# A fused Perceiver block on one core: another order of score units, maxima and passes on TensorE, and of the DMAs ahead of the loop

## Chip, cores, metric

One core of a Trainium2 chip runs the whole block in one launch. The metric is device time in microseconds, the median of several executions; lower is better.

## What is computed

The block is cross-attention, causal self-attention and a slot-routing feed-forward layer, each behind a layer norm and with a residual. Nearly all of the time goes to the cross-attention: 4 batches, 256 queries of width 256, 4096 keys of width 192, 16 heads of width 16.

```python
def _L0_xattn_ref(query, key_value, Wq, bq, Wk, bk, Wv, bv, Wo, bo):
    ...
    q = (query @ Wq + bq).reshape(B, Nq, H, D).transpose(0, 2, 1, 3)
    k = (key_value @ Wk + bk).reshape(B, Nkv, H, D).transpose(0, 2, 1, 3)
    v = (key_value @ Wv + bv).reshape(B, Nkv, H, D).transpose(0, 2, 1, 3)
    attn = jnp.einsum('bhqd,bhkd->bhqk', q, k) * scale
    attn = jnp.clip(attn, -CLAMP, CLAMP)
    attn = jax.nn.softmax(attn, axis=-1)
    ...
    x = jnp.einsum('bhqk,bhkd->bqhd', attn, v).reshape(B, Nq, Cq)
    return x @ Wo + bo
...
x = x + _L0_xattn_ref(_layernorm(x, axis=-1), ctx_768, ...)
x = x + _L0_attn_ref(_layernorm(x, axis=-1), ...)
x = x + _L0_ffn_ref(_layernorm(x, axis=-1), ...)
```

## The kernel before

**Tiles, units, groups.** The cross-attention is done in `NQ` = 16 tiles `q` of one batch and four heads. A tile has `UQ` = 64 units `t`; unit `n = 64 q + t`. A unit stands for two things: a block of scores of one head (two matmuls of 256 query columns against 128 keys each, `score_half`, L1794, into one bank of `st`), and, 76 units ahead (`AHEAD`), a maximum (one matmul of 512 key columns, `max_unit`, L1780, into a bank of the ring `mx0`, `mx1`, `misc`), from which DVE takes the row maximum (`reduce_unit`, L1218). The maxima of a tile must be known before its scores, since the softmax shift is put into the query operand. PE emits four units as one group, at `t % 4 == 0`; at the end of the group comes the burst of 8 value matmuls of the group before it (`values`, L1826, 16 in the trace, on all 128 rows and in four column strips).

**Row halves.** Scores and maxima of heads `j` = 0 and 2 lie on partitions 0 to 63 of keys and queries, those of heads 1 and 3 on 64 to 127. In the projections of later chunks of the context to keys and values (`passes`, L1740, into `kps`) passes 1 to 4 (`high`, `e` = 1) use partitions 64 to 127 and passes 5 to 9 (`low_`, `e` = 0) partitions 0 to 63; pass 5 waits for the semaphore `high_done` that pass 4 increments. A chunk takes two groups. Key jobs are chunks 20 to 63 and value jobs 17 to 63, so the groups of tiles 0 to 10 and six of tile 11 have passes. The heads of maxima run 0, 2, 1, 3 in a group (`head_of_max`).

**Scores to values.** ScalarE takes the exponential of each unit (L1026) in the order of `unit_at`. The three banks of `st` go round in the order of `st_users`; a unit waits until the exponential three places back is done (`st_free`). Once in a tile the ring also serves `turn_shift` (L1807), 9 small matmuls which turn the next tile's shift rows; the unit three places behind the shift waits for `shift_set` (ScalarE, L938) and for `flag_abs`, which DVE gives when it has read the flag (L1250).

**The shift chain.** `shift_step` puts one small step of the next tile's shift behind DVE's maximum of units 52, 53, and so on: rowmax (L1224), clamp (L1227), L1231, L1233, L1236, L1240, L1245 (its semaphore `m_3` lets `turn_shift` start), then at 60 the flag and at 61 its comparison.

**POOL** splits the new keys (L693, L695) and the context chunks (L743, L745) into two parts, in program order with the test of the flag at a tile's end; behind the test it increments `clip_done`, for which the first values burst of the tile waits. It also writes the ones columns of `v4`, the later half at the end of tile 1 (L806).

**SP** issues the DMAs in program order: key blocks of the ring `kst` (`load_block`, 12 slots), query tiles (`load_q`), context chunks (`load_parted`), the keys' and queries' way through scratch memory (`write_k`, `write_q`), and the low bound of the clipping (`write_low`, `read_low`, which waits until the written row has landed). Ahead of the loop it stands in this order: blocks 8 and 9, `load_q(1)`, chunk 20, blocks 10 and 11, `load_q(2)`, the halves of chunks 17 and 18, `write_k` 16 to 18, chunk 21, `write_k(19)`, `write_q` 1 to 3, two bias rows, small vectors in the loop, `write_low(0)`, `read_low(0)`, block 12.

The order of a group is written out by hand; it begins, with `some` the nine passes, so:

```python
if more: max_unit(n + AHEAD)
score_half(n + 1, 0); score_half(n + 1, 1)
score_half(n, 0); next(some, None); score_half(n, 1); next(some, None)
```

## Time and profile before

| | us |
|---|---|
| median of 3 runs | 1128.7 |
| lowest, highest | 1120.8, 1130.07 |
| the profiled execution | 1128.7 |
| its span, first to last instruction | 1126.9 |
| PE matmuls busy | 1037.6 (92%) |
| DVE busy | 826.1 (73%) |
| ScalarE busy | 718.4 (64%) |
| POOL busy | 378.5 (34%) |
| mean granted TensorE clock | 0.976 |

The busy time of PE includes matmuls that overlap in the pipeline and whose ends are modelled, so 92% does not say that PE is at its peak. The loop over the units takes from about 120 to 920 us; the stages behind it are not touched.

### The profile page before, as it was taken

Reading aid. Unit: us, or ns where it says so; the run is one execution under the profiler, and the core shown is the slowest. Engines: PE = TensorE matmul, PEld = TensorE weight load, DVE = VectorE, ACT = ScalarE, POOL = GpSimd, SP = SyncE. Lnnn points to the kernel's source line nnn. Section 1 sums busy time; section 2 is a strip of 40 time slices with the busy share of each in tenths; the row PEclk is TensorE's granted clock in tenths of the full one; section 3 lists DMA queues with packets and bytes.
Section 4 is the critical chain, followed back from the end, with each engine's and each line's share of the span. In section 5 each row is a group of like instructions: output and inputs, shape, how many; then the busy total and the mean of one; then the engine's idle time right before and its main releaser. Section 6 shows DMA issues by size and latency. Waiting matters only on the chain.

```text
span 1126.9 us, 29329 instructions
## 1 busy us (share of the span) xinstructions
PE 1037.6 (92%) x11489; PEld 710.5 (63%) x11489; DVE 826.1 (73%) x1520; ACT 718.4 (64%) x1413; POOL 378.5 (34%) x437
## 2 busy tenths in 40 slices
PE   7799789989999899999999999999999888978997
PEld 6677566666666676766667666655655455646655
DVE  7667778878787788888888888888888123692553
ACT  2222568878787778888888887777677554414342
POOL 5633534544544454445535442040000001103320
PEclk9999899999999999999999999999999699998999
DMA  7854765555556465655547464234541100000001
GB/s 219 239 167 106 219 180 160 166 153 155 160 146 188 133 176 149 184 152 165 168 137 202 142 178 133 71 96 125 154 114 35 48 2 1 1 1 2 3 1 38
DMA packets 120724, 137.24 MB, mean 122 GB/s; under 512 B 21351, under 2 KB 92906, under 8 KB 120554
## 3 DMA queue, kind: packets, MB, share of 16 engines
q1 hardware_dynamic: 115082, 128.86, 39.8%
q10 hardware_dynamic: 5472, 6.23, 2.1%
q8 instruction: 93, 1.52, 0.6%
q14 instruction: 77, 0.63, 0.2%
HBM read 97.20 MB, written 37.81 MB: 120 GB/s over the span
## 4 chain that ended last, share of the span: by engine, by line
PE 73%; DVE 16%; ACT 5%; issue 4%; DMA 1%; SPq 1%; ACTq 0%; POOLq 0%; DVEq 0%
PE acc L1826 21%; PE st L1794 12%; PE mx L1780 11%; PE kps L1740 8%; DVE mxp L1218 7%; PE misc L1780 5%; DVE free_k L1473 2%; ACT prob L1026 2%; PE st L1635 1%; PE mx L1776 1%; PE setB L2082 1%; ACT prob L1113 1%; PE st L1996 1%; PE mx L1630 1%; DVE spad L1240 1%
## 5 line engine op out<-in xcount | busy, mean ns | idle before, releaser
L1218 DVE TENSOR_REDUCE mxp<-mx 128x1 f32<-128x512 f32 x709 | 464.3, 682 | 95.6 <-PE mx L1780 67.5
L1026 ACT ACTIVATE prob<-st 128x512 f32<-128x512 f32 x704 | 377.7, 597 | 130.6 <-PE st L1794 129.8
L1794 PE MATMUL st<-qst,kst 51*128 51x256 f32 x2048 | 393.1, 297 | 16.5 <-DVE flagf L1250 8.1
L1794 PEld LDWEIGHTS st<-qst,kst 51*128 51x128 f32 x2048 | 308.8, 189 | 39.6 <-ACT prob L1026 12.7
L1780 PE MATMUL mx<-kst,qst 51*128 51x512 f32 x633 | 272.7, 455 | 9.5 <-DVE mxp L1218 6.6
L1218 DVE TENSOR_REDUCE mxp<-misc 128x1 f32<-128x512 f32 x315 | 214.8, 682 | 40.0 <-PE misc L1780 39.9
L1026 ACT ACTIVATE xn<-st 128x512 f32<-128x512 f32 x320 | 172.1, 597 | 50.8 <-PE st L1794 50.5
L1826 PE MATMUL acc<-prob,v_raw 128*17 128x256 f32 x2816 | 189.6, 387 | 4.8 <-ACT prob L1026 2.7
L1780 PEld LDWEIGHTS mx<-kst,qst 51*128 51x128 f32 x633 | 116.3, 186 | 87.4 <-issue 54.2
L1780 PE MATMUL misc<-kst,qst 51*128 51x512 f32 x315 | 143.0, 454 | 9.7 <-DMA kst<-kscr 4.8
L1740 PE MATMUL kps<-w_hi,ctx_p 64*128 64x256 f32 x564 | 138.0, 307 | 0.0
L1740 PE MATMUL kps<-ctx_p,w_hi 64*128 64x256 f32 x528 | 132.6, 317 | 3.5 <-DVE w_lo L1339 3.5
L745 POOL TENSOR_TENSOR ctx_p<-ctx,ctx_p 128x512 fp32r<-128x512 f32 x91 | 116.9, 1285 | 7.3
L1826 PEld LDWEIGHTS acc<-prob,v_raw 128*17 128x17 f32 x2816 | 65.4, 97 | 65.1 <-ACT prob L1026 3.8
L1740 PEld LDWEIGHTS kps<-w_hi,ctx_p 64*128 64x128 f32 x564 | 97.7, 186 | 5.0
L1740 PEld LDWEIGHTS kps<-ctx_p,w_hi 64*128 64x128 f32 x528 | 93.4, 189 | 10.5 <-DVE w_lo L1339 3.8
L743 POOL CAST ctx_p<-ctx 128x512 fp32r<-128x512 f32 x91 | 55.8, 613 | 107.5 <-PE kps L1740 107.5
L1826 PE MATMUL acc<-xn,v_raw 128*17 128x256 f32 x1280 | 86.3, 388 | 4.7 <-issue 4.7
L693 POOL CAST kraw<-kraw 128x512 fp32r<-128x512 f32 x50 | 30.6, 613 | 176.5 <-ACT kraw L910 157.0
L1780 PEld LDWEIGHTS misc<-kst,qst 51*128 51x128 f32 x315 | 58.5, 186 | 48.1 <-issue 26.6
L1740 PE MATMUL kps<-w_lo,ctx_p 64*128 64x256 f32 x282 | 74.2, 277 | 0.0
L1740 PE MATMUL kps<-ctx_p,w_lo 64*128 64x256 f32 x264 | 70.8, 281 | 0.0
(427 smaller groups left out, 1272.0 us busy)
## 6 DMA issues: line engine op xcount, KB each, us to landing
kst<-kscr SPq DMA_DIRECT2D x240, 128.0 KB, 2.6
kscr<-kraw SPq DMA_DIRECT2D x100, 256.0 KB, 2.6
kst<-kscr SPq DMA_DIRECT2D x240, 64.0 KB, 2.6
ctx<-in_ctxT SPq DMA_DIRECT2D x93, 128.0 KB, 2.6
ctx<-in_ctxT SPq DMA_DIRECT2D x184, 64.0 KB, 2.3
low<-lscr SPq DMA_DIRECT2D x16, 512.0 KB
kscr<-prob SPq DMA_DIRECT2D x16, 256.0 KB, 4.0
kscr<-o_sb SPq DMA_DIRECT2D x12, 256.0 KB, 2.8
```

Source lines behind the costliest of these rows:

```text
L693: pool.tensor_copy(first.bitcast(F32R), full).then_inc(k_1, 1)
L743: pool.tensor_copy(hi, raw).then_inc(part_step, 1)
L745: pool.tensor_tensor(lo, raw, hi.bitcast(F32), ALU.subtract).then_inc(part_step, 1)
L1026: act.activation(exps(unit_at(n)), st_bank("scores", unit_at(n))[:, :], ACT.Exp).then_inc(exp_done, 1)
L1113: act.activation(pexp[n % 3], setB[:, :, 0:3 * P], ACT.Exp).then_inc(a_exp, 1)
L1218: dve.reduce_max(at, bank_of_max(n)[:, :], AX.X).then_inc(max_red, 1)
L1240: dve.scalar_tensor_tensor(sparts[:, :, :, 1], sres[:, :, :], 1.0, sres[:, :, :], ALU.mult, ALU.max).then_inc(m_2, 1)
L1473: dve.tensor_reduce(amax[:, 2 * b + qt, :, r], bank[:, :, qt * P:(2 * qt + 1) * P], AX.X, ALU.max, negate=True).then_inc(a_max, 1)
L1740: mm = pe.matmul(kps[:, g * CH:(g + 1) * CH], ctx_part[:, col] if m else w_part[:, col], w_part if m else ctx_part, start=(i == 0), stop=( ...
L1780: pe.matmul(bank_of_max(n)[:, :], qst[row, 2 * (q % 3) + j // 2, qt * P:(qt + 1) * P], kst[row, j // 2, at:at + 512], start=True, stop=Tru ...
L1794: mm = pe.matmul(st_bank("scores", n)[:, h * T:(h + 1) * T], kst[row, j // 2, at:at + P], qst[row, 2 * (q % 3) + j // 2, :], start=True, s ...
L1826: mm = pe.matmul(acc[32 * j:32 * j + VW, 0:T], v4[:, q // 4 % 2 * 32 + n, h, :], exps(UQ * q + 4 * (n // 2) + j)[:, n % 2 * T:(n % 2 + 1) ...
```

## The change

PE's group is emitted in another order, with the last unit of a group of four pushed into the next group: first the two halves of unit 4g - 1 and of unit 4g in alternation, then their two maxima, then units 4g + 2 and 4g + 1 with their maxima and the passes between them. The order of exponentials and banks becomes 0, 2, 1, 3. To keep the orders consistent, the shift takes its bank one unit earlier (58), the sums of the tile before are taken at unit 6, ScalarE's copies of projected chunks stand one unit earlier, and its two steps for the shift too. The clamp and all steps behind it up to L1245 move one unit later on DVE; the flag stays at 60. The last score unit is issued behind the loop. SP issues `write_q` and the bias rows earlier and chunk 20 later; POOL writes both halves of the ones columns ahead of the loop; DVE transposes the low bound ahead of the three low weights.

```diff
-            if t == 7 and 0 < q < NQ - 1:
+            if t == 6 and 0 < q < NQ - 1:
                 mx_users.append(("finish", q - 1))
...
-            return n // 4 * 4 + (1, 0, 2, 3)[n % 4]
+            return n // 4 * 4 + (0, 2, 1, 3)[n % 4]
...
-            if t == 59 and q + 1 < NQ:
+            if t == 58 and q + 1 < NQ:
                 st_users.append(("shift", q + 1))
...
             load_q(1)
+            for n in range(10, RB):
+                load_block(n)
+            load_q(2)
+            write_q(1)
             sp.wait_ge(v_ps, VLEAD)
             sp.wait_ge(k_ps, 17)
             load_parted(0, KLEAD)
-            for n in range(10, RB):
-                load_block(n)
-            load_q(2)
             for c in (17, 18):
                 sp.wait_ge(k_ps, c + 1)
                 sp.dma_start(ctx4[C2:P, late_slot[c], 1, :], a["ctxT"][c, P:C, :]).then_inc(ctx_in[late_slot[c]], 16)
+            write_q(2)
+            write_q(3)
+            for n, name in enumerate(("L0_xattn_bo", "L0_attn_bo")):
+                sp.dma_start(bo[:, n, :], a[name].rearrange("(o n) -> o n", o=1).to_broadcast([P, D])).then_inc(bo_in, 16)
             for c in range(16, KLEAD - 1):
                 write_k(c)
             sp.wait_ge(k_ps, KLEAD)
             load_parted(1, KLEAD + 1)
             write_k(KLEAD - 1)
-            for b in range(1, B):
-                write_q(b)
-            for n, name in enumerate(("L0_xattn_bo", "L0_attn_bo")):
...
             pool.memset(v4[:, 0:32, :, DH:VW], 1.0).then_inc(vcol_set, 1)
+            pool.wait_ge(qscr_w, 256)
+            pool.memset(v4[:, 32:64, :, DH:VW], 1.0).then_inc(vcol_set, 1)
...
-                if q == 1:
-                    pool.wait_ge(qscr_w, 256)
-                    pool.memset(v4[:, 32:64, :, DH:VW], 1.0).then_inc(vcol_set, 1)
...
-                if t % 4 == 2:
+                if t % 4 == 1:
                     c = k_job(q, t // 8)
...
+                if t == 57 and q + 1 < NQ:
+                    low_bound(q + 1)
                 if t == 58 and q + 1 < NQ:
-                    low_bound(q + 1)
-                if t == 59 and q + 1 < NQ:
                     shift_rows(q + 1)
...
                     dve.reduce_max(rowmax[:, :, :], mxp[:, q % 2, :, :, :], AX.X).then_inc(m_row, 1)
+                elif t == 53:
                     dve.wait_ge(m_row, q + 1)
                     wait(dve, low_col, q)
                     dve.tensor_scalar(shift[:, :, :], rowmax[:, :, :], CLIP, -CLIP, ALU.min, ALU.max).then_inc(m_clip, 1)
-                elif t == 53:
+                elif t == 54:
...
-                elif t == 56:
+                elif t == 57:
...
+            turn_low(0)
+
             dve.wait_ge(part_step, 3)
...
-            turn_low(0)
...
-                if t == 7 and q > 0:
+                if t == 6 and q > 0:
                     take_sums(q - 1)
...
+                    if n:
+                        score_half(n - 1, 0)
+                    score_half(n, 0)
+                    if n:
+                        score_half(n - 1, 1)
+                    score_half(n, 1)
+                    if n and n - 1 + AHEAD < NU:
+                        max_unit(n - 1 + AHEAD)
                     if more:
                         max_unit(n + AHEAD)
-                    score_half(n + 1, 0)
-                    score_half(n + 1, 1)
-                    score_half(n, 0)
                     next(some, None)
-                    score_half(n, 1)
+                    score_half(n + 2, 0)
+                    next(some, None)
+                    score_half(n + 2, 1)
                     next(some, None)
                     if more:
                         max_unit(n + 1 + AHEAD)
                     next(some, None)
                     next(some, None)
-                    score_half(n + 2, 0)
+                    score_half(n + 1, 0)
+                    next(some, None)
+                    score_half(n + 1, 1)
+                    next(some, None)
                     if more:
                         max_unit(n + 2 + AHEAD)
...
+            for h in range(2):
+                score_half(NU - 1, h)
             values(NQ - 1, 15)
```

On PE, the first part of a group with passes stands so in the kernel before, near the end of tile 6, behind its first maximum and the first score half (`kps` with `w_hi` or `w_lo` is a pass, `st` a score half, `mx` or `misc` a maximum; the last row is pass 5):

```order
L1794 MATMUL st<-qst,kst 128x256
L1794 MATMUL st<-qst,kst 128x256 [waits exp_done]
L1740 MATMUL kps<-w_hi,ctx_p 128x256 [waits k_full,part_step]
L1794 MATMUL st<-qst,kst 128x256
L1740 MATMUL kps<-w_hi,ctx_p 128x256
L1780 MATMUL mx<-kst,qst 128x512 [waits max_red]
L1740 MATMUL kps<-w_lo,ctx_p 128x256
L1740 MATMUL kps<-w_hi,ctx_p 128x256
L1794 MATMUL st<-qst,kst 128x256 [waits exp_done]
L1780 MATMUL mx<-kst,qst 128x512 [waits max_red]
L1794 MATMUL st<-qst,kst 128x256
L1740 MATMUL kps<-w_hi,ctx_p 128x256 [waits high_done]
```

and so in the changed kernel, from the group's first row to pass 5:

```order
L1795 MATMUL st<-qst,kst 128x256 [waits exp_done] x2
L1795 MATMUL st<-qst,kst 128x256 x2
L1781 MATMUL mx<-kst,qst 128x512 [waits max_red]
L1781 MATMUL misc<-kst,qst 128x512 [waits max_red]
L1741 MATMUL kps<-w_hi,ctx_p 128x256 [waits k_full,part_step]
L1795 MATMUL st<-qst,kst 128x256 [waits exp_done]
L1741 MATMUL kps<-w_hi,ctx_p 128x256
L1795 MATMUL st<-qst,kst 128x256
L1741 MATMUL kps<-w_lo,ctx_p 128x256
L1781 MATMUL mx<-kst,qst 128x512 [waits max_red]
L1741 MATMUL kps<-w_hi,ctx_p 128x256
L1741 MATMUL kps<-w_hi,ctx_p 128x256 [waits high_done]
```

The scores of the unit before the group have come in at its head, and two maxima stand ahead of pass 1 where there was one. The maximum that stood between passes 4 and 5 is gone from there, and the two halves of the array are fed in turn.

On PE, the group behind the shift, where a score waits for the flag (`flag_abs`), before:

```order
L1780 MATMUL mx<-kst,qst 128x512 [waits max_red,stacks_in1]
L1794 MATMUL st<-qst,kst 128x256 [waits exp_done]
L1794 MATMUL st<-qst,kst 128x256
L1794 MATMUL st<-qst,kst 128x256 [waits exp_done]
L1740 MATMUL kps<-w_hi,ctx_p 128x256 [waits v_out,part_step]
L1794 MATMUL st<-qst,kst 128x256
L1740 MATMUL kps<-w_hi,ctx_p 128x256
L1780 MATMUL mx<-kst,qst 128x512 [waits max_red]
L1740 MATMUL kps<-w_lo,ctx_p 128x256
L1740 MATMUL kps<-w_hi,ctx_p 128x256
L1794 MATMUL st<-qst,kst 128x256 [waits flag_abs,shift_set]
```

and in the changed kernel:

```order
L1795 MATMUL st<-qst,kst 128x256 [waits exp_done] x2
L1795 MATMUL st<-qst,kst 128x256 x2
L1781 MATMUL misc<-kst,qst 128x512 [waits max_red]
L1781 MATMUL mx<-kst,qst 128x512 [waits max_red,stacks_in1]
L1741 MATMUL kps<-w_hi,ctx_p 128x256 [waits v_out,part_step]
L1795 MATMUL st<-qst,kst 128x256 [waits flag_abs,shift_set]
L1741 MATMUL kps<-w_hi,ctx_p 128x256
L1795 MATMUL st<-qst,kst 128x256
L1741 MATMUL kps<-w_lo,ctx_p 128x256
L1781 MATMUL mx<-kst,qst 128x512 [waits max_red]
L1741 MATMUL kps<-w_hi,ctx_p 128x256
```

Passes 2 to 4 stand ahead of the score that waits for the flag in the first and behind it in the second.

On DVE, the shift chain of the same tile and the flag, before:

```order
L1231 TENSOR_REDUCE spad<-shift 128x1 [waits shift_ps,m_clip]
L1233 TENSOR_SCALAR spad<-shift 128x4x2
L1218 TENSOR_REDUCE mxp<-mx 128x1 [waits max_ps]
L1236 SCALAR_TENSOR_TENSOR sres<-shift,spad 128x8 [waits m_1]
L1218 TENSOR_REDUCE mxp<-mx 128x1 [waits max_ps]
L1240 SCALAR_TENSOR_TENSOR spad<-sres 128x4x2 [waits m_res]
L1218 TENSOR_REDUCE mxp<-misc 128x1 [waits max_ps]
L1245 TENSOR_TENSOR spad<-sres,spad 128x4x2 [waits m_clip,m_2]
L1218 TENSOR_REDUCE mxp<-mx 128x1 [waits max_ps] x2
L1218 TENSOR_REDUCE mxp<-misc 128x1 [waits max_ps]
L1218 TENSOR_REDUCE mxp<-mx 128x1 [waits max_ps]
L1250 TENSOR_REDUCE flagf<-st 1x1 [waits flag_set,shift_ps]
```

and in the changed kernel, where the lines are one higher (L1246 is the L1245 of before):

```order
L1232 TENSOR_REDUCE spad<-shift 128x1 [waits shift_ps,m_clip]
L1234 TENSOR_SCALAR spad<-shift 128x4x2
L1218 TENSOR_REDUCE mxp<-mx 128x1 [waits max_ps]
L1237 SCALAR_TENSOR_TENSOR sres<-shift,spad 128x8 [waits m_1]
L1218 TENSOR_REDUCE mxp<-misc 128x1 [waits max_ps]
L1241 SCALAR_TENSOR_TENSOR spad<-sres 128x4x2 [waits m_res]
L1218 TENSOR_REDUCE mxp<-mx 128x1 [waits max_ps]
L1246 TENSOR_TENSOR spad<-sres,spad 128x4x2 [waits m_clip,m_2]
L1218 TENSOR_REDUCE mxp<-mx 128x1 [waits max_ps]
L1218 TENSOR_REDUCE mxp<-misc 128x1 [waits max_ps]
L1218 TENSOR_REDUCE mxp<-mx 128x1 [waits max_ps]
L1251 TENSOR_REDUCE flagf<-st 1x1 [waits flag_set,shift_ps]
```

From the clamp on, each operation stands one maximum later, and the flag stays at its place behind the maximum of unit 60.

## Rows read from the trace of the kernel before

**Rows 1.** The first line of the page.
```profile
span 1126.9 us, 29329 instructions
```

**Rows 2.** Two 40 us windows: busy us and instructions of each engine, clock, DMA.
```profile
520.00:560.00 40.00, 38.56 (x504) 27.02 (x501) 34.09 (x65) 32.73 (x69) 19.89 (x23) 1.00 0.56 160
...
760.00:800.00 40.00, 38.20 (x391) 23.80 (x391) 34.23 (x67) 29.31 (x59) 1.03 (x2) 1.00 0.46 130
```

**Rows 3.** Timeline of one group: start us, length us, engine, line, operation.
```profile
503.73 0.49 PE L1780 MATMUL mx<-kst,qst 51*128 51x512 f32 x1
...
504.26 0.69 DVE L1218 TENSOR_REDUCE mxp<-mx 128x1 f32<-128x512 f32 x1 [0.45 <-PE mx L1780]
...
504.30 0.39 PE L1780 MATMUL misc<-kst,qst 51*128 51x512 f32 x1
...
504.43 0.28 PE L1740 MATMUL kps<-ctx_p,w_hi 64*128 64x256 f32 x1
...
504.52 0.28 PE L1794 MATMUL st<-qst,kst 51*128 51x256 f32 x1
...
504.78 0.18 PEld L1740 LDWEIGHTS kps<-ctx_p,w_hi 64*128 64x128 f32 x1
...
505.00 0.18 PEld L1780 LDWEIGHTS mx<-kst,qst 51*128 51x128 f32 x1
...
505.01 0.38 PE L1740 MATMUL kps<-ctx_p,w_hi 64*128 64x256 f32 x1
...
505.47 0.28 PE L1740 MATMUL kps<-ctx_p,w_lo 64*128 64x256 f32 x1
...
505.67 1.06 PE L1826 MATMUL acc<-xn,v_raw 128*17 128x256 f32 x16
...
506.66 0.49 PE L1780 MATMUL misc<-kst,qst 51*128 51x512 f32 x1
```

**Rows 4.** Timeline of the shift chain at the end of tile 6, DVE and POOL.
```profile
477.28 0.49 PE L1780 MATMUL mx<-kst,qst 51*128 51x512 f32 x1
...
478.49 0.21 DVE L1224 TENSOR_REDUCE rowmax<-mxp 128x8 f32<-128x64 f32 x1
...
480.73 1.28 POOL L695 TENSOR_TENSOR kraw<-kraw 128x512 f32<-128x512 f32 x1
...
481.20 0.86 DVE L1240 SCALAR_TENSOR_TENSOR spad<-sres 128x8 bf16<-128x8 f32 x1
...
481.96 0.61 POOL L743 CAST ctx_p<-ctx 128x512 fp32r<-128x512 f32 x1
...
482.56 0.18 DVE L1245 TENSOR_TENSOR spad<-sres,spad 128x8 bf16<-128x8 f32 x1
```

**Rows 5.** Timeline of the group behind that shift, PE and DVE.
```profile
484.24 0.41 PE L1807 MATMUL st<-identb,spad 128*32 128x128 bf16 x9
...
484.57 0.50 PE L1780 MATMUL mx<-kst,qst 51*128 51x512 f32 x1
...
485.71 0.27 DVE L1250 TENSOR_REDUCE flagf<-st 1x1 f32<-1x128 f32 x1
...
486.13 0.36 PE L1794 MATMUL st<-qst,kst 51*128 51x256 f32 x1 [0.57 <-DVE flagf L1250]
...
487.13 1.06 PE L1826 MATMUL acc<-xn,v_raw 128*17 128x256 f32 x16
```

**Rows 6.** Timeline where the loop begins: SP's queue, and PE's wait.
```profile
132.45 1.34 SPq L543 DMA_DIRECT2D lscr<-lowr  x4
...
138.03 0.35 SPq L550 DMA_DIRECT2D low<-lscr  x1
...
138.49 0.37 SPq L452 DMA_DIRECT2D kst<-kscr  x1
...
144.37 0.66 PE L1780 MATMUL misc<-kst,qst 51*128 51x512 f32 x1 [4.82 <-DMA kst<-kscr]
```

**Rows 7.** POOL at the end of tile 1; the window in which TensorE's clock was low.
```profile
231.08 1.02 POOL L806 MEMSET v_raw<- 128x512 f32 x1 [0.23 <-POOL ctx_p L745]
...
236.70:240.10 3.40, 3.09 (x35) 1.84 (x37) 0.23 (x2) 0.00 (x0) 2.80 (x4) 0.50 0.70 194
```

More of the change, by code:

```diff
@@ L598, in _ @@
             write_k(KLEAD - 1)
-            for b in range(1, B):
-                write_q(b)
-            for n, name in enumerate(("L0_xattn_bo", "L0_attn_bo")):
-                sp.dma_start(bo[:, n, :], a[name].rearrange("(o n) -> o n", o=1).to_broadcast([P, D])).then_inc(bo_in, 16)
             small = [(slots[n * SL:(n + 1) * SL, :], a["L0_ffn_slot_init"]) for n in range(2)]
@@ L1233, in shift_step @@
                     dve.tensor_scalar(sparts[:, :, :, 0], shift[:, :, :], -1.0, None, ALU.mult).then_inc(m_1, 1)
-                elif t == 54:
+                elif t == 55:
                     dve.wait_ge(m_1, q + 1)
@@ L1237, in shift_step @@
                                              ALU.mult, ALU.subtract).then_inc(m_res, 1)
-                elif t == 55:
+                elif t == 56:
                     dve.wait_ge(m_res, q + 1)
@@ L1789, in score_half @@
                     st_free(pe, "scores", n)
-                    if t == unit_at(0):
+                    if t == 0:
                         pe.wait_ge(shift_set, 2 * q + 2)
@@ L1951, in _ @@
                     next(some, None)
-                    score_half(n + 2, 0)
+                    score_half(n + 1, 0)
+                    next(some, None)
+                    score_half(n + 1, 1)
+                    next(some, None)
                     if more:
                         max_unit(n + 2 + AHEAD)
-                    score_half(n + 2, 1)
                     next(some, None)
-                    if more:
-                        max_unit(n + 3 + AHEAD)
-                    next(some, None)
-                    next(some, None)
-                    score_half(n + 3, 0)
-                    next(some, None)
-                    score_half(n + 3, 1)
                     next(some, None)
```

## The prediction

> **What bounds the kernel now.** I read the page first, then two windows of the main loop against each other, then the timeline of a single group, then the places where groups are longer than the rest. The execution in the profile took 1128.7 us, 1.8 us more than its span [rows 1], and is itself the median of the three runs, so the sum below starts from 1128.7. A measurement of this kernel can tell about 1% (11.3 us) from no change.
>
> Most of the time is the loop over 1024 units in groups of four. A window in which every group has the nine projection passes and one that has none hold nearly the same number of DVE instructions (65 and 67), though PE runs 504 matmuls in one and 391 in the other [rows 2]. So neither PE's work nor DVE's alone (34 of 40 us busy) sets the pace. The timeline of one group shows what does [rows 3], with times from its start at 503.73: the first maximum matmul; DVE starts on it at +0.53 and needs 0.69; the fourth maximum needs the bank this frees and loads at +1.27 (505.00); the passes and scores queued behind it last until the values burst at +1.94 (505.67); the next group starts 0.99 later. Sum 0.53 + 0.69 + 0.05 + 0.67 + 0.99 = 2.93 us. The cycle goes through PE and DVE in turn, and DVE sits idle 0.45 us in it.
>
> **The new order of a group with passes.** There are 91 jobs of two groups each, 182 groups with passes, in tiles 0 to 10 and the first six groups of tile 11. PE's two row halves work beside each other: 503.73 to 505.67 holds 25 units of 256 columns, which at some 0.115 us each would be 2.9 us in a single file. From rows 3: a 512-column matmul holds its half for 0.23 us (504.30 to 504.52), a 256-column one 0.115, a first load after a wait adds 0.11, pass 5 waits for the end of pass 4 and loads 0.35 after pass 4's start (504.43 to 504.78), and the burst starts 0.20 after the last pass (505.47 to 505.67).
> The DVE path: two pairs of score halves now stand ahead of the first maximum, so it streams 0.23 later and DVE starts at 0.76; the fourth maximum loads at 0.76 + 0.69 + 0.05 = 1.50. Behind it stand only passes 8 and 9, not scores. With it 0.11 + 0.21 + 0.10 = 0.42 remain, so this path would open the burst at 1.92, before 1.94.
> The pass path: in the upper half, ahead of pass 4, there stand two score halves, a 512-column maximum and passes 1 to 3, where before there were two score halves and passes 1 to 3. Pass 4 therefore starts at 0.70 + 0.215 = 0.915, pass 5 loads at 1.27, and passes 5 to 9 follow each other in the lower half: 1.27 + 0.11 + 4 x 0.118 = 1.85, burst at 2.05. That is 0.11 behind 1.94. Before, the same chain had slack under the DVE path; now it is the later of the two. The part of the period ahead of the burst goes from 1.94 to 2.05, and I take +0.105. Of the 182 groups 33 belong to the boundaries below, which leaves 149: **+15.6 us**. Bounds: -2 if the DVE path alone counts, +30 if the chain is twice as late. The sum takes the value nearest to rows 3. In groups without passes only the DVE path is left: 2.92 against 2.93, nothing.
>
> **The flag at the end of a tile.** The score unit that takes over the shift's bank waits until DVE has read the flag from it. Before, DVE reduces one maximum of the new group and then the flag: group starts 484.57, flag 485.71 to 485.98, score at 486.13 (+1.56), burst at 487.13 [rows 5]. Now two maxima stand ahead of the flag, and the first comes 0.23 later: the flag starts at 0.76 + 2 x 0.60 = 1.96, and the score at 1.96 + 0.27 + 0.15 = 2.38. And that score now stands ahead of passes 2 to 4, which before ran while it waited: from it to the burst are 0.11 + 2 x 0.118 (pass 4), 0.35 (pass 5), 0.11 + 4 x 0.118, 0.20 = 1.48 where it was 1.00. Burst at 3.86, before at 2.56: +1.3. In 11 tiles with passes 14.4, in three without passes only 0.8 each, 2.4 (maximum and scores behind the flag, no passes): **+16.8 us**. Bounds: 14 x 0.5 = 7 and 14 x 1.3 = 18.
> A rule bears on this: the Trainium skill (TensorE: Matmul & The Clock Gate, Step-by-step: what each phase is for) says that only weight loads are pulled ahead and matmuls stay in program order. Rows 5 agree: the maximum behind the waiting score starts with it. By the rule the passes behind the score wait, as priced above.
>
> **The shift chain.** It moves back one DVE step. At present its last result is ready at 482.74 and the shift matmuls start at 484.24, 1.5 us of slack [rows 4, 5]; but the chain's inserted operations delay the fourth maximum of the group, and from 477.28 to 484.57 two groups take 7.29. Two of them are long only because POOL is at work: L1240 takes 0.86 and ends just behind POOL's L695, while L1245, which meets a gap in POOL's work, takes 0.18 [rows 4]. With the chain a step later the fourth maximum is ahead of those waits and loads on time, but the last result becomes late: rowmax moves to +1.97 (before +1.21), and I place the chain against POOL's four operations (same phase, since they follow the last pass). Either L1236 waits for L695 and L1245 for L745, result at 6.73 and next group at 7.13 (-0.16), or L1233 and L1240 are the ones caught, next group at 7.80 (+0.51). Which one depends on some 0.03 us. Middle, 11 times 0.17: **+1.9 us** (-1.8 to +5.6).
> The Trainium skill (GPSIMD Engine Reference, Specifications) says the two engines share an SBUF interface when DVE reads two SBUF inputs; rows 4 agree with 0.86 against 0.18. By the rule too the chain only changes which operation pays.
>
> **POOL.** The memset of the later half of v4's ones columns leaves the end of tile 1, where it took 1.0 us on the way to the release of the next tile's values [rows 7]: -1.0. The cover in front of that release also grows by 0.2 in each of the six tiles that wait there: -1.2. After the wait at tile 1 the clock was at 1.2 GHz for 3.4 us [rows 7]; with a shorter wait it may stay at 2.4, worth 1.4, taken at half: -0.7. Together **-2.9 us** (-4 to 0). Ahead of the loop the memset delays the first values by 1.5 us at most, under the wait below.
>
> **SP ahead of the loop.** The same DMAs are issued in another order; only a wait of 1.2 us near 106 us goes. Today block 12 is issued at 138.49, behind a read that waited until 138.03 for a write issued from 132.45 on, and PE waits 4.82 us for it [rows 6]. All this moves 1.2 earlier, perhaps a little more with less traffic: **-1.8 us** (-5 to +1). The context chunk that lands later is covered by the low weights, which end later still. DVE's transpose of the low bound, put ahead of the low weights, costs them 0.1.
>
> **The end.** The last score unit is now issued behind the last-but-one values burst, so its exponential (0.6) and the latencies stand open: **+1.2 us**. Other edits (bias and pv steps, unit numbers) only keep the orders consistent: 0.
>
> Sum: 15.6 + 16.8 + 1.9 - 2.9 - 1.8 + 1.2 = +30.8, and 1128.7 + 30.8 = 1159.5 us.
>
> **Rivals.**
> Faster by packing. If alternation of the halves decides, a group is 13 units in the longer half: 0.11 + 13 x 0.115 + 0.10 + 0.99 = 2.69 us, DVE's four reductions at 0.60 being below it. Then 149 x -0.24 = -36, with the other terms +15.2: 1108. For it: each half is never handed two in a row except passes 8 and 9. Against: DVE's turn and the wait between passes 4 and 5 are both in rows 3 and are not removed. The Trainium skill (TensorEngine Tiling (Array Packing), Key Properties) states that tiles load and multiply independently, which is what this rival leans on; rows 3 show that the old order already overlaps. Chance 0.1.
> Groups unchanged. Only the DVE path counts, 149 x -0.01: 1128.7 + 15.2 - 1.5 = 1142. Chance 0.2. It goes wrong if pass 5 loads later than 1.15 in the new groups. Just inside it: the flag costs half, 1135.
> Clock. PE now idles 1.5 us for the flag and up to 1 us for the shift at each tile's end. If that draws the clock to 1.2 GHz as the 2.5 us wait did ahead of 236.7 [rows 7], each of 14 tiles loses some 1.3 more: 1159.5 + 18 = 1178. Against: a window with a tile's end in it, and its 0.57 us flag wait as in rows 5, has a granted clock of 1.00 throughout [rows 2]. Chance 0.1.
> Start of the loop mended: block 12 in time, -5 and no low clock there, -1.5: 1154. It lies within the forecast's range.
>
> **How the numbers follow.** Forecast (1147 to 1172) 0.55, unchanged groups 0.2, clock 0.1, packing 0.1, the rest 0.05 on small net effects. Slower by over 1% (above 1140) holds the forecast, the clock and half and more of the second rival: 0.76. Within 1% takes its lower part and mixtures: 0.14. Faster by over 1%: 0.10. The range 1135 to 1176 leaves out packing and the worst clock case.
>
> **What would show it.** Right: groups with passes at 3.03 to 3.05 us between bursts, without passes at 2.92; pass 5 at +1.27; the flag read at +1.96 and the group there some 4.85 long (3.54 before); DVE's L1245 or L1240 stretched by POOL; PE's DMA wait near 140 us a little over a microsecond shorter. Wrong: a steady group at or under 2.93, or the flag group under 4.2.

## The result, and the profile after

The changed kernel takes 1178.7 us (median of 4 runs, 1176.1 to 1179.9) against 1126.5 (1120.8 to 1130.1) for the kernel before: ratio 1.047, 95% interval 1.041 to 1.052. It is slower, as predicted, but by 52 us where the prediction had 31, and 2.7 us above the upper end of its range. In every ratio of this document an execution more than 1.5% above the fastest of its kernel is left out (one of four of `e1_old_front` and of `e8_before_flag61`), while the medians are over all executions.

The first line of the page of the changed kernel, and two lines of PE's waits between 180 and 930 us (engine, line, what is waited for: us in total, times, longest); the third line is the same view of the kernel before.

```profile
span 1176.4 us, 29330 instructions
```
```profile
PE st L1795 <- DVE flagf L1251: 21.9, 14, 1.7
PE st L1808 <- DVE spad L1246: 5.7, 10, 0.6
```
```profile
PE st L1794 <- DVE flagf L1250: 7.5, 13, 0.6
```

So the wait for the flag went from 0.57 us [rows 5] to 1.56 on the mean, in all 14 tiles. In ten of them, tiles 0 to 9, another wait of 0.57 us, for the shift, stands ahead of it.

**A group with passes.** The timeline of one in the changed kernel (start us, length us, engine, line, operation), to be laid beside rows 3:

```profile
542.64 0.50 PE L1795 MATMUL st<-qst,kst 51*128 51x256 f32 x4
542.99 0.40 PE L1781 MATMUL mx<-kst,qst 51*128 51x512 f32 x2
543.22 0.28 PE L1741 MATMUL kps<-ctx_p,w_hi 64*128 64x256 f32 x1
...
543.58 0.75 PE L1741 MATMUL kps<-ctx_p,w_hi 64*128 64x256 f32 x2
543.95 0.38 PE L1795 MATMUL st<-qst,kst 51*128 51x256 f32 x1
...
544.52 0.28 PE L1741 MATMUL kps<-ctx_p,w_lo 64*128 64x256 f32 x1
544.73 1.06 PE L1827 MATMUL acc<-xn,v_raw 128*17 128x256 f32 x16
545.72 0.50 PE L1795 MATMUL st<-qst,kst 51*128 51x256 f32 x4
```

The row at 543.58 holds two passes: pass 4, at +0.94 of the group, and pass 5, which can't start until pass 4 is through. The last pass starts at +1.88, the burst at +2.09, and the period is 3.08 us (3.06 to 3.08 between bursts in every such group). In groups without passes it is 2.93, as before.

**The end of a tile.** The group behind the shift of tile 8, from its start at 619.11:

```profile
617.99 0.73 DVE L1246 TENSOR_TENSOR spad<-sres,spad 128x8 bf16<-128x8 f32 x1
...
618.78 0.40 PE L1808 MATMUL st<-identb,spad 128*32 128x128 bf16 x9 [0.58 <-DVE spad L1246]
619.11 0.51 PE L1795 MATMUL st<-qst,kst 51*128 51x256 f32 x4
...
619.70 0.28 PE L1741 MATMUL kps<-w_hi,ctx_p 64*128 64x256 f32 x1
619.89 1.29 DVE L1218 TENSOR_REDUCE mxp<-mx 128x1 f32<-128x512 f32 x2 [0.59 <-PE mx L1781]
621.10 0.27 DVE L1251 TENSOR_REDUCE flagf<-st 1x1 f32<-1x128 f32 x1
621.51 0.35 PE L1795 MATMUL st<-qst,kst 51*128 51x256 f32 x1 [1.54 <-DVE flagf L1251]
621.51 0.39 PE L1741 MATMUL kps<-w_hi,ctx_p 64*128 64x256 f32 x1
...
623.08 0.56 PEld L1827 LDWEIGHTS acc<-prob,v_raw 128*17 128x17 f32 x16
```

Flag at +1.99 and score at +2.40 (foretold 1.96 and 2.38). Pass 2 stands behind the waiting score and starts in the same instant; the burst follows at +3.97 (foretold 3.86), 5.93 us behind the one before it. This tile end had the full clock. Most others had not. Windows of 10 us from the shift matmuls on, 14 in all (busy us and instructions of PE, weight loads, DVE, ScalarE, POOL; then the granted clock of TensorE, the DMA share, GB/s):

```profile
183.03:193.03 10.00, 8.28 (x85) 4.96 (x87) 6.00 (x12) 6.28 (x12) 1.88 (x2) 0.83 0.17 46
...
290.92:300.92 10.00, 8.20 (x102) 5.54 (x103) 6.92 (x14) 7.40 (x15) 3.18 (x3) 1.00 0.21 58
344.46:354.46 10.00, 8.27 (x66) 5.46 (x67) 5.38 (x11) 5.31 (x10) 3.16 (x3) 0.65 0.16 43
401.39:411.39 10.00, 8.28 (x85) 5.03 (x87) 6.03 (x12) 6.28 (x12) 3.16 (x3) 0.83 0.22 61
...
618.78:628.78 10.00, 8.19 (x100) 5.48 (x102) 6.89 (x14) 7.36 (x15) 2.09 (x3) 1.00 0.16 45
...
872.95:882.95 10.00, 8.35 (x73) 4.62 (x71) 5.93 (x12) 5.43 (x10) 0.00 (x0) 0.68 0.25 70
```

Nine of the 14 read below 1.00 (0.65 to 0.83), which is a part of the window at 1.2 GHz and the rest at 2.4. In the kernel before, the 14 windows behind the shift all read 1.00; its two low stretches at tile ends (3.4 us each, one of them in [rows 7]) come later, behind waits of 2.3 to 2.4 us for the first values of tiles 2 and 5. The count is that of one execution: the profiles of `e6_k_writes_first` and `e1_old_front`, with the same loop and the same waits, have 12 low windows of 14 each. Over the whole run the clock is 0.957 (median of the runs), before 0.979. Since there are only two levels, 2 x (1 - clock) x span is the time at 1.2 GHz: 101 us against some 47.

**Ahead of the loop.** PE's wait before the first values, and what ScalarE waited for:

```profile
137.31 0.55 PE L1741 MATMUL kps<-ctx_p,w_hi 64*128 64x256 f32 x1 [9.01 <-ACT kraw L910]
```
```profile
136.69 0.47 ACT L910 ACTIVATE kraw<-kps,bk 128x256 f32<-128x256 f32 x1 [10.56 <-DMA kscr<-o_sb]
```
```profile
130.46 1.43 SPq L486 DMA_DIRECT2D kscr<-o_sb  x2
```

The wait of 4.82 us for block 12 [rows 6] is gone, and one of 9.01 us has come in its place: ScalarE may not overwrite its buffer with chunk 20 until chunk 18 has been written out, and SP issues that write at 130.46, behind the last writes of q, two bias rows and the writes of chunks 16 and 17. The first burst comes at 140.4 (before 128.7).

### The profile page after: what moved, and what is told of

Its sections match the earlier page's. It is cut to its first block, busy times and chain, and to the rows that moved or that the text cites. A ratio compares the mean times of both kernels' runs of the same rounds, so it can differ in the third digit from the quotient of the medians.

```text
span 1176.4 us, 29330 instructions
## 1 busy us (share of the span) xinstructions
PE 1068.4 (91%) x11489; PEld 696.2 (59%) x11489; DVE 822.7 (70%) x1520; ACT 726.3 (62%) x1413; POOL 378.6 (32%) x437
## 4 chain that ended last, share of the span: by engine, by line
PE 78%; DVE 9%; ACT 4%; SPq 3%; issue 3%; DMA 1%; ACTq 0%; POOLq 0%
PE acc L1827 22%; PE st L1795 16%; PE kps L1741 15%; PE mx L1781 7%; PE misc L1781 4%; DVE mxp L1218 3%; DVE free_k L1474 2%; PE setB L2087 1%; ACT prob L1113 1%; ACT prob L1026 1%; DMA kscr<-o_sb 1%; PE acc L1636 1%; PE mx L1631 1%; PE st L2001 1%; PE mx L1777 1%
## 5 line engine op out<-in xcount | busy, mean ns | idle before, releaser
L1026 ACT ACTIVATE prob<-st 128x512 f32<-128x512 f32 x704 | 386.5, 599 | 142.5 <-PE st L1795 142.2
L1795 PE MATMUL st<-qst,kst 51*128 51x256 f32 x2048 | 365.9, 326 | 30.6 <-DVE flagf L1251 21.9
L1795 PEld LDWEIGHTS st<-qst,kst 51*128 51x128 f32 x2048 | 252.0, 192 | 163.6 <-issue 68.0
L1781 PE MATMUL mx<-kst,qst 51*128 51x512 f32 x633 | 226.6, 410 | 0.0
L1026 ACT ACTIVATE xn<-st 128x512 f32<-128x512 f32 x320 | 180.3, 598 | 50.1 <-PE st L1795 50.0
L1741 PE MATMUL kps<-ctx_p,w_hi 64*128 64x256 f32 x528 | 125.4, 304 | 19.7 <-ACT kraw L910 9.0
L1741 PE MATMUL kps<-w_hi,ctx_p 64*128 64x256 f32 x564 | 132.6, 298 | 8.5
L1781 PE MATMUL misc<-kst,qst 51*128 51x512 f32 x315 | 129.1, 410 | 0.0
L746 POOL TENSOR_TENSOR ctx_p<-ctx,ctx_p 128x512 fp32r<-128x512 f32 x91 | 116.9, 1284 | 7.3
L1781 PEld LDWEIGHTS mx<-kst,qst 51*128 51x128 f32 x633 | 106.0, 192 | 1.4 <-DVE mxp L1218 0.2
L696 POOL TENSOR_TENSOR kraw<-kraw 128x512 f32<-128x512 f32 x50 | 64.0, 1280 | 4.0
```

The costliest lines, as they stand in the source:

```text
L696: pool.tensor_tensor(full, full, first, ALU.subtract).then_inc(k_2, 1)
L746: pool.tensor_tensor(lo, raw, hi.bitcast(F32), ALU.subtract).then_inc(part_step, 1)
L1026: act.activation(exps(unit_at(n)), st_bank("scores", unit_at(n))[:, :], ACT.Exp).then_inc(exp_done, 1)
L1741: mm = pe.matmul(kps[:, g * CH:(g + 1) * CH], ctx_part[:, col] if m else w_part[:, col], w_part if m else ctx_part, start=(i == 0), stop=( ...
L1781: pe.matmul(bank_of_max(n)[:, :], qst[row, 2 * (q % 3) + j // 2, qt * P:(qt + 1) * P], kst[row, j // 2, at:at + 512], start=True, stop=Tru ...
L1795: mm = pe.matmul(st_bank("scores", n)[:, h * T:(h + 1) * T], kst[row, j // 2, at:at + P], qst[row, 2 * (q % 3) + j // 2, :], start=True, s ...
```

## Experiments

Ratios are to the kernel before, run on the same chip. Below, "order" is the part of a difference that comes from longer or shorter groups at the full clock, "clock" the part that comes from time at 1.2 GHz, and a window is "low" when its granted clock is below 1.00.

### The two halves of the change

The old front in the changed kernel (SP's order, place of the memset and of the low bound's transpose as before), and the new front alone in the kernel before:

```diff
             load_q(1)
+            for n in range(10, RB):
+                load_block(n)
+            load_q(2)
+            write_q(1)
...
+            write_q(2)
+            write_q(3)
```

> The changed kernel with the DMA order of before ahead of the loop, the later ones columns written at the end of tile 1 again, and the low bound transposed behind the low weights. Theory (the moved writes of chunks 16 to 18 made ScalarE's first chunk copy, and so PE, wait 9 us): PE's wait for ScalarE's kraw copy near 128 us is gone, the first values burst is back near 129 us, block 12 is waited for again (4 to 6 us), POOL's memset costs 1 us at tile 1; in sum 2 to 7 us faster than the changed kernel. Rival (the front only shifts the wait for block 12): within 1.5 us of the changed kernel.

Measured: 1178.6 us, ratio 1.045 (1.039 to 1.051), like the changed kernel (1.047). This lies nearer to the rival, but the interval is 7 us wide to either side, so that it doesn't rule out the theory's lower end. In the trace the wait for kraw is gone, the first burst comes at 130.5, and block 12 is waited for again, by 2.8 us.

> The kernel before with only the new front (DMA order, ones columns, transpose). Theory: the same 9 us wait of PE for the copy of chunk 20 as in the changed kernel, in place of the 4.8 us wait for block 12; 1 to 6 us slower than before, steady groups at 2.93, no low clock at tile ends but for the two of before. Rival (the front gains, as forecast): 2 to 5 us faster.

Measured: 1127.6 us, ratio 1.0014 (0.998 to 1.005), +1.6 us (-2 to +5), within the theory's 1 to 6, with the rival's gain of 2 to 5 us just outside the interval. Its trace has PE waiting 8.4 us for ScalarE's kraw. The front is worth a few us at most either way, so nearly all of the 52 us come from the loop.

### The flag

In the changed kernel, DVE reads the flag two units or one unit earlier; in the kernel before, one unit earlier or one later:

```diff
-                elif t == 60:
+                elif t == 58:
...
-                elif t == 61:
+                elif t == 59:
```

> The changed kernel with DVE's read of the flag moved from behind the maximum of unit 60 to behind that of unit 58, and the comparison from 61 to 59. Theory (two maxima ahead of the flag hold the score unit, and this wait draws the low clock at the tiles' ends): bursts across the tile's end 4.1 to 4.4 instead of 5.93 us, the 4.4 to 4.5 us groups behind it back at 3.07 in most tiles; 14 x 1.6 = 22 plus 8 to 14 for the clock, so 25 to 38 us faster than the changed kernel. Rival (the low clock comes from elsewhere, as from the longer groups): only 18 to 24 us faster and as many low windows. Second rival (DVE's chain, not the flag, holds that group): under 8 us.

Measured: 1151.3 us, ratio 1.023 (1.018 to 1.027), 27.4 us faster than the changed kernel. The burst comes 4.93 us behind the one before instead of 5.93 (the forecast of 4.1 to 4.4 missed). The flag is not the last thing waited for any more:

```profile
602.35 0.28 DVE L1251 TENSOR_REDUCE flagf<-st 1x1 f32<-1x128 f32 x1
...
603.61 0.38 PE L1795 MATMUL st<-qst,kst 51*128 51x256 f32 x1 [0.52 <-ACT qst L938]
```

One of the 14 windows behind the shift is below 1.00, and the time at 1.2 GHz is 59 us. Of the 27.4 us, 11 x 1.0 + 3 x 0.4 = 12.2 are the shorter groups; 42 us less at 1.2 GHz are more than the other half, since some 4 us come back as waits for the first values of tiles 2 to 5 (5.4 us in this trace, 1.1 in that of the changed kernel).

> The changed kernel with DVE's flag read one maximum earlier (with two it was 27 us faster). Theory (order and clock are two costs of the same wait): the group behind the flag is 0.6 us shorter, 14 x 0.6 = 8.4 us, and the clock, which falls at 8 of 14 tile ends behind a wait of 1.56 us, falls at fewer behind one of 1 us: 4 to 12 us more. 1158 to 1166. Rival (the clock goes by the phase of the tile's end and not by the length of the wait): 1169 to 1172, low clock at 6 or more tile ends.

Measured: 1158.3 us, ratio 1.028 (1.024 to 1.032). Group 5.34 (-0.59; -0.41 in the three tiles without passes), 4 of 14 windows low, 69 us at 1.2 GHz, and the wait is 0.94:

```profile
560.02 0.35 PE L1795 MATMUL st<-qst,kst 51*128 51x256 f32 x1 [0.94 <-DVE flagf L1251]
```

11 x 0.59 + 3 x 0.41 = 7.7 of the 20.4 us are order, and I put the other 13 down to the clock, with 32 us less at 1.2 GHz: the theory.

> The changed kernel with passes 2 to 4 and the third maximum ahead of the score that waits for the flag, at the tile's end alone. Theory (these four instructions stood behind the waiting score and were added to the group, 1.48 us from that score to the burst, where it was 1.00): the group behind the flag is 0.4 to 0.6 us shorter in the 11 tiles with passes, 5 to 6 us; TensorE stands still 0.35 to 0.5 us less, so the low clock comes at fewer tile ends, 2 to 12 us more: 1161 to 1172. Rival (the burst waits for DVE's fourth maximum anyway): group unchanged, over 1175.

```diff
                     next(some, None)
+                    if t == 60 and q + 1 < NQ:
+                        next(some, None)
+                        next(some, None)
+                        next(some, None)
+                        if more:
+                            max_unit(n + 1 + AHEAD)
+                        score_half(n + 2, 0)
+                        score_half(n + 2, 1)
+                    else:
```

Measured: 1165.0 us, ratio 1.035 (1.031 to 1.039). The burst comes 5.34 behind the one before it: 0.59 less, in the 11 tiles with passes, and from the score to the burst it is 0.99 instead of 1.57:

```profile
504.73 0.27 PE L1741 MATMUL kps<-w_hi,ctx_p 64*128 64x256 f32 x1
506.18 0.51 PE L1795 MATMUL st<-qst,kst 51*128 51x256 f32 x4 [1.17 <-DVE flagf L1251]
...
507.17 1.06 PE L1827 MATMUL acc<-xn,v_raw 128*17 128x256 f32 x16
```

Four of 14 windows are low, 81 us at 1.2 GHz. 11 x 0.59 = 6.5 of 13.7 us are order: the theory.

> The kernel before with DVE's flag read one maximum earlier. The prediction put the 0.57 us that the score unit waits there down to DVE alone. Theory A: the wait goes, 14 x 0.5 = 7 us faster. Theory B: ScalarE's two copies of the shift rows end at 485.91, only 0.07 ahead of the flag, and the same score waits for both: under 2 us faster, the wait is then named for ScalarE's qst. I expect B.

Measured: 1126.0 us, ratio 1.0004 (0.998 to 1.003): theory B. The group is 3.63 instead of 3.76, and the wait is ScalarE's.

> The kernel before with DVE's flag read one maximum later, so that its score unit waits about 1.2 us instead of 0.57 in the old order. Theory (a PE that stands still longer at a tile's end draws the low clock there): 14 x 0.6 = 8.4 us of wait, and low-clock stretches at three or more of 14 tile ends, 2 to 10 us more, mean granted clock under 0.975: 1135 to 1146. Rival (the low clock of the changed kernel comes from its denser groups and not from the wait): 1133 to 1136 and no more low-clock time than before.

Measured: 1150.8 us (four runs, 1134.7 to 1160.1), ratio 1.016 (1.008 to 1.024); the median lies above the 1135 to 1146 of the theory. The group is 4.36 instead of 3.76 (4.26 instead of 3.67 without passes), as foretold, and the mean clock of the four runs is 0.982, 0.962, 0.956 and 0.945 as they get slower. So the longer wait lowers the clock in the old order too, though not through low windows at three tile ends: the profiled run, the slowest of the four, has one, behind the same wait of 1.2 us as the other 13, and it doesn't end. From the end of tile 13 on, all of tile 14 ran at 1.2 GHz, at 4.56 us a group:

```profile
838.00:923.00 85.00, 82.55 (x544) 47.88 (x536) 40.31 (x80) 42.58 (x78) 1.81 (x1) 0.50 0.15 49
```

### The group with passes

> The changed kernel with the two leading maxima of a group ahead of the four score halves. Theory (with passes the chain over pass 4 and pass 5 sets the group, without passes the turn over DVE): groups with passes stay within 0.02 of 3.07 us, groups without passes fall from 2.93 to 2.70 to 2.80; the flag comes 0.2 earlier in each tile. In all 10 to 20 us faster. Rival (DVE's turn sets both kinds): groups with passes fall too, to 2.85 to 2.9, in all 35 to 50 us faster. Rival (order within the halves is of no effect): nothing moves.

```diff
+                    if n and n - 1 + AHEAD < NU:
+                        max_unit(n - 1 + AHEAD)
+                    if more:
+                        max_unit(n + AHEAD)
                     if n:
                         score_half(n - 1, 0)
                     score_half(n, 0)
```

Measured: 1183.1 us, ratio 1.050 (1.045 to 1.055), a miss by 14 us and more. Groups with passes stay at 3.07, since the upper half still has the same two score halves, a maximum and three passes ahead of pass 4; in whatever order they stand, pass 4 comes no earlier. And groups without passes went from 2.93 to 3.07. There the scores start 0.34 later, and the last of them wait for ScalarE's exponential in front of the fourth maximum. The weight loads' waits between 760 and 820 us:

```profile
PEld st L1795 <- ACT prob L1026: 5.8, 11, 0.5
PEld mx L1781 <- DVE mxp L1218: 4.7, 11, 0.4
```

The flag group gained 0.21 (5.72). So in groups with passes DVE's turn was not the bound, and in those without, where it was, the lead was lost again to the wait for ScalarE.

> The changed kernel, leaving out part of the computation: one of the four upper-half passes of each projection job (w_lo with the high part, first chunk), so that the lower half's first pass waits for the third upper one. Theory (the chain over the passes of the upper half sets the group, pass 5 at +1.30 of it): pass 5 loads 0.12 earlier, groups with passes take 2.94 to 2.97 us between bursts instead of 3.07, and the groups without passes stay at 2.93; 182 groups by 0.10 to 0.13 and a little at the flags: 17 to 25 us faster than the changed kernel, 1154 to 1162, if the clock does what it does there. Rival (DVE's turn, with its first maximum 0.23 later, sets the group): still 3.05 or more, under 5 us faster.

The kernel leaves out the third of the four upper passes of each job:

```diff
-                high = [(w_hi, 0, 0), (w_hi, 1, 0), (w_lo, 0, 0), (w_hi, 0, 1)]
+                high = [(w_hi, 0, 0), (w_hi, 1, 0), (w_hi, 0, 1)]
```

Measured: 1182.4 us, ratio 1.048 (1.044 to 1.052), and yet each step of the group is as the theory had it. From the group's start at 535.19 the lower half's first pass (the second of the row at 536.00) and the rest follow 0.16 earlier, and the burst comes at +1.93, in a period of 2.93 (2.92 to 2.95 in all tiles):

```profile
535.19 0.50 PE L1795 MATMUL st<-qst,kst 51*128 51x256 f32 x4
...
536.00 0.72 PE L1741 MATMUL kps<-w_hi,ctx_p 64*128 64x256 f32 x2
...
536.91 0.28 PE L1741 MATMUL kps<-w_lo,ctx_p 64*128 64x256 f32 x1
537.12 0.41 PE L1827 MATMUL acc<-prob,v_raw 128*17 128x256 f32 x4
```

So the chain over the upper passes is what sets 3.07. The 20 to 25 us that this gave were taken back by the clock: now all 14 windows behind a shift are low. The flag wait is the same 1.56 us, but the wait for the shift ahead of it has grown, from 0.57 to 0.83 us in ten tiles, since the groups ahead of it are shorter while the shift chain takes as long as before. That wait, two of the windows, and the steady stretch between two tile ends:

```profile
507.82 0.40 PE L1808 MATMUL st<-identb,spad 128*32 128x128 bf16 x9 [0.83 <-DVE spad L1246]
```
```profile
507.82:517.82 10.00, 8.46 (x65) 5.71 (x65) 5.47 (x12) 5.31 (x10) 1.88 (x2) 0.63 0.09 26
562.41:572.41 10.00, 8.46 (x65) 5.71 (x65) 5.47 (x12) 5.31 (x10) 1.88 (x2) 0.63 0.09 22
```
```profile
520.50:560.00 39.50, 39.50 (x498) 25.36 (x495) 33.85 (x61) 33.13 (x68) 18.47 (x20) 1.00 0.59 177
```

At each of the first ten tile ends three groups take 6.83, 5.12 and 4.15 us instead of about 5.8 (an estimate, 5.93 less the 0.14), 2.93 and 2.93: 4.4 us, ten times over, and 178 us in all at 1.2 GHz.

### The front, and a faster version

> The changed kernel with the three writes of k chunks 16 to 18 put ahead of the last writes of q and the biases on SP's queue. Theory (ScalarE's copy of chunk 20 waits for the write of chunk 18, 9.0 us of PE's time ahead of the first values): the wait shrinks to under 2 us, first burst near 131 to 133, and the block that was late before is in time or under 3 us late: 4 to 8 us faster than the changed kernel, 1171 to 1175. Rival (another transfer of the same front ends as late, since the front before and the front after come to the same time): within 2 us of 1178.7.

Measured: 1180.5 us, ratio 1.046 (1.041 to 1.051): the rival on time, but the trace says more. The first burst comes at 137.3, not at 131 to 133. The wait for the write is nearly gone (ScalarE 1.9 us, PE 0.34), and another stands behind it: POOL's second memset, which the change put ahead of the loop and which waits for the last write of q. POOL's branch comes after it, and the values after that; that the burst at 137.27 waited for this chain is read from the order of the rows, and tested by the last run of this section:

```profile
132.50 1.01 POOL L756 MEMSET v_raw<- 128x512 f32 x1 [3.33 <-DMA qscr<-v_raw]
...
137.27 1.91 PE L1827 MATMUL acc<-prob,v_raw 128*17 128x256 f32 x16 [5.07 <-issue]
```

> A version of the kernel before: the memset of v4's later ones columns moved from the end of tile 1 into the middle of it, the four bias additions moved from the ends of tiles 1 to 4 to the end of tile 11, and the flag read one maximum earlier. Theory (POOL's work at the ends of tiles 1 to 4 delays the release of the next tile's values; these ends take 1.7 to 2.5 us more than tile 7's, and twice the clock falls behind them): 8.4 us of waits and up to 2.6 of low clock go, 7 to 11 us faster than the kernel before, 1115 to 1120. Rival (the release comes late for another reason, the register load behind POOL's branch, 3.8 us): under 3 us faster.

The flag is read at 59 as in `e7_before_flag59`, and the rest of the edit is:

```diff
                         ctx_split(q, k + 2)
+                        if k == 3 and q == 1:
+                            late_ones()
-                if q == 1:
-                    pool.wait_ge(qscr_w, 256)
-                    pool.memset(v4[:, 32:64, :, DH:VW], 1.0).then_inc(vcol_set, 1)
-                if 1 <= q <= 4:
+                if q == 11:
                     pool.wait_ge(bo_in, 32)
-                    add_bias(0, (q - 1,))
-                    pool.wait_ge(x_bias, q)
+                    add_bias(0)
+                    pool.wait_ge(x_bias, 4)
```

Measured: 1116.9 us (8 runs), ratio 0.992 (0.988 to 0.995), 8.5 us faster than the kernel before, the middle of the theory. The flag's part of the edit was alone worth nothing that could be measured (1.0004). The end of tile 1 is to be laid beside rows 7. There POOL had 2.3 us more to do behind L745, and the first values of tile 2 came at 237.01, 5.4 us behind the burst before them. Here they are the third row, 2.94 behind the burst before them (the second), without a wait:

```profile
232.94 1.29 POOL L745 TENSOR_TENSOR ctx_p<-ctx,ctx_p 128x512 fp32r<-128x512 f32 x1
...
234.92 0.56 PEld L1832 LDWEIGHTS acc<-prob,v_raw 128*17 128x17 f32 x16
...
237.86 0.56 PEld L1832 LDWEIGHTS acc<-xn,v_raw 128*17 128x17 f32 x16
```

> The version with POOL's work moved, and with SP's queue ahead of the loop in the changed kernel's order but the writes of k chunks 16 to 18 ahead of the last writes of q; no memset ahead of the loop. Theory (the new front gained nothing because two things ate what it gave: ScalarE's copy of chunk 20 behind the write of chunk 18, and, once that is gone, the memset that waits until 132.5 for the last write of q, with POOL's branch of 3.8 us behind it; with neither, the first values start near 132 and the block of k that came 4 to 5 us late is in time): 4 to 7 us faster than the version without the new front, 1110 to 1113, ratio to the kernel before 0.985 to 0.989. Rival (the first values wait for yet another part of the front, or the block is late all the same): within 2 us of 1116.9.

Measured: 1111.3 us (6 runs), ratio 0.989 (0.984 to 0.994); 5.6 us below the version before it (6.2 by their differences to the kernel before). The two intervals overlap, so the times alone don't show this step; the traces do: the first burst comes at 127.7 (131.8 without the new front), and the wait for block 12 is 2.7 us (3.8). This is the fastest version of the study, 14.7 us under the kernel before.

## Why the prediction was off

**The step that failed is the clock's.** The forecast priced what the flag does to the order and nothing for the clock; the clock stood among the rivals with 0.1, though with the right mechanism and nearly the right price (1178 at +18 us). What spoke against it there, a window with a tile's end and its 0.57 us wait at a clock of 1.00 [rows 2], says nothing of a wait of 1.5 us. The runs have the missing points: in the new order, with waits of 0.5, 0.94, 1.2, 1.3 (`e4_maxima_first`) and 1.56 us on the mean, 1, 4, 4, 8 and 9 of 14 windows are low, and 12 in the two other profiles with 1.56. That the price came out near 18 is partly luck: the rival had 1.3 us at each of 14 ends, where nine ends lost between 1.4 and 6.4. What a microsecond at 1.2 GHz costs can be read from runs of one kernel: the fastest and the slowest of 13 of the kernel before are 1116.9 and 1131.8 us of span with 31 and 75 us at 1.2 GHz, 0.34 each, and fits through the runs of the five kernels with six or more of them give 0.30 to 0.40. The 54 us more at 1.2 GHz are then 16 to 22 us, an estimate that holds the 18 of the rival. The bursts of the two traces give nearly the same: at the nine low tile ends the groups are together 23 us longer than the same groups at the full clock, over 54 us at 1.2 GHz, and in the kernel before two ends lose 2.6, which leaves 20. The Trainium skill (TensorE: Matmul & The Clock Gate, Terms) reckons the penalty as the throttled time times (1 - K/N), which at half the clock is 0.5 for each microsecond; by it the difference would be 27 us. The measurements decide, for 0.30 to 0.42; why they stay below 0.5 was not tested.

**Groups with passes (+15.6).** Right in kind: pass 4, the wait of pass 5, burst at +2.05. It came at +2.09, so +0.14 a group and 149 x 0.14 = +21; leaving out one upper pass took the whole of it away. The rival of unchanged groups and the rival of packing are both gone with that.

**The flag (+16.8) and the chain (+1.9).** Flag and score came within 0.03 us of the forecast, the burst 0.11 later. The old wait of 0.57 was not DVE's alone, as `e7_before_flag59` shows: ScalarE's copies of the shift end as late. The chain met POOL in the first of the two ways that were foretold: L1246 takes 0.73 beside POOL's L746, the result is ready 6.73 after the group's start, the next group but one starts at 7.12 (7.13), and the middle of the two ways was too much. A tile end with passes costs 1.2 us of order at a full clock where I had 1.47, and with the group of the first values 0.11 more; one without passes 0.6 (0.8). Together some 16, where 18.7 stood. That passes queue behind the score was tested: put ahead of it they gave back 0.59 us each time. The Trainium skill (TensorE: Matmul & The Clock Gate, Step-by-step: what each phase is for) says that only weight loads are pulled ahead while matmuls stay in program order; the score and pass 2, which both start at 621.51, agree.

**POOL (-2.9).** Mis-sized. The kernel before loses 8.0 us between 225 and 480 at the first values of tiles 2 to 5, nearly all of it to POOL's work at the tile's end. Moving that work away gained 8.5 with the old order, and the changed kernel has next to none of these waits, since its tile ends are longer. I had counted 2.2 of it (and 0.7 for the clock).

**SP ahead of the loop (-1.8).** Wrong: "The same DMAs are issued in another order; only a wait of 1.2 us near 106 us goes". Two things waited for these very DMAs: ScalarE's copy for the write of k, and the memset, taken at "1.5 us at most", for the write of q. Together they ate the gain, and the new front came to +1 (-2 to +5).

**The end (+1.2)** can't be told apart from the clock: behind the last shift the changed kernel's stretch is 2.5 us shorter in the two profiles, with less time at 1.2 GHz.

In sum 21 + 16 - 8 + 1 + 19 = 49 of the 52 us. The rest is not placed; 2.7 us lie ahead of 118 us in the profiled run, in code that wasn't changed, where two stretches of 3.4 us near 40 and 50 us ran at 1.2 GHz, which the profile of the kernel before lacks.

What stays open is why the same flag wait of 1.56 us draws the low clock at 9 or 12 ends with one loop, mostly for 3.4 us, and at 14 with another, for 10.2 us in ten tiles. In the second the wait for the shift ahead of it is longer too (0.83 us against 0.57), PE has less work around it, and the first ten tiles are all 54.6 us long; these were not told apart. The wait for the shift is not needed: in the changed kernel 8 of 10 ends that have it are low and 1 of 4 that don't, in `e6_k_writes_first` 9 of 10 and 3 of 4. And a wait of 1.2 us drew it at 1 of 14 ends in the old order, without that other wait, where 0.94 us drew it at 4 in the new one.

## What to carry to other kernels

Price a lengthened wait of TensorE twice, once for the order and once for the clock, and look for the second price in rows whose wait is as long as the new one, not as the old. Where two resources take turns, find the chain inside the group that comes last (here a semaphore between two passes), since a reordering that leaves the same instructions ahead of it moves nothing. And a DMA moved back in a queue is priced by who waits for its completion, buffers to be freed among them, not by its own issue time.

## What the runs showed of the hardware

- A wait of TensorE of 1.54 to 1.66 us is enough for the granted clock to fall to 1.2 GHz, at 9, 12, 12 and 14 of 14 tile ends in four profiles; waits near 0.5 us did it at none or one of 14.
- Once low, the clock can stay low over work that is otherwise steady: 85 us at 0.50 while PE was busy for 82.55 of them. This was seen in one execution, the slowest of four of `e8_before_flag61`.
- Less work for PE can end in a lower clock: with one pass in nine left out, and the wait for the shift 0.26 us longer by that, the mean clock was 0.924 or 0.925 in all four runs (0.957 before), and the kernel was no faster.
